# Chunked attention behind a channel attention: partition halves hold a head pair instead of a chunk pair

## The diff under test

The column halves of the score tiles hold the two heads of a pair, for one chunk, in place of two chunks for four heads. The outputs then leave in channel order, and the output projection uses the plain 128x128 weights. Scores, maxima and values are cut to match. In TensorE's list `rb1` goes behind `k0` and `k1`, and `rb0` behind `wo0`; VectorE normalises the second half ahead of the mask rows and the statistics, and the first half behind the first projection's eviction.

```diff
-PLACE = {0: ["M", "rb1", "k0", "k1"], 1: ["A", "q0", "S", "q1", "V0"], 2: ["QA", "rb0", "wo0", "V1", "PM"],
+PLACE = {0: ["M", "k0", "k1", "rb1"], 1: ["A", "q0", "S", "q1", "V0"], 2: ["QA", "wo0", "rb0", "V1", "PM"],
          3: ["y0", "wo1", "y1"]}
 ORDER = [name for s in range(NQ) for name in PLACE[s]]
-LAST_BODY = ["rb1", "rb0", "wo0", "wo1"]
+LAST_BODY = ["rb1", "wo0", "rb0", "wo1"]
...
-        mrow = sb("mrow", [C, NP, CH])
+        mrow = sb("mrow", [C, HALF])
-        WOh, WOl = sb("WOh", [C, 4, C], F32R), sb("WOl", [C, 4, C], F32R)
+        WO = sb("WO", [C, C])
+        WOh, WOl = sb("WOh", [C, C], F32R), sb("WOl", [C, C], F32R)
-        Vz = sb("Vz", [C, 2, NP, H, 2, D])
+        Vz = sb("Vz", [C, 2, NC, HP, 2, D])
-        PT = sb("PT", [C, 2, 2, H, CH])
+        PT = sb("PT", [C, 2, CQ, HP, CH])
-        On = sb("On", [C, 2, 2, NP // 2, CH])
+        On = sb("On", [C, 2, HALF])
...
+            def exps(at, s, half):
                 n = NQ * at.par + s
-                j = NP * at.par + 2 * s + pp
                 past(act, sc_ready, at, 2 * NQ, 0, 2 * s + 2)
                 past(act, pv_done, at, NQ, 0, s - 1)
-                col = nb[:, 2 * NP * at.i + j:2 * NP * at.i + j + 1] if at.fixed() else nb[:, bass.ds(at.i * (2 * NP) + j, 1)]
-                for r in range(RG):
-                    nc.scalar.activation(PT[:, n % 2, pp, HR * r:HR * r + HR, :],
-                                         SC[r][:, QW * pp:QW * pp + QW].rearrange("p (h q) -> p h q", q=CH), ACT.Exp,
-                                         bias=col).then_inc(exp_done, 1)
+                for c in (2 * half, 2 * half + 1):
+                    j = NC * at.par + CQ * s + c
+                    col = nb[:, 2 * NC * at.i + j:2 * NC * at.i + j + 1] if at.fixed() else nb[:, bass.ds(at.i * (2 * NC) + j, 1)]
+                    nc.scalar.activation(PT[:, n % 2, c].rearrange("p (r a) q -> p r (a q)", r=RG), SC[:, :, C * c:C * c + C],
...
-                        o = Vz[rows, n, 4 * j:4 * j + 4, :, c, :]
-                        s = src[rows, :].rearrange("p (n h d) -> p n h d", n=4, d=D)
-                        bias = bv[rows, :].rearrange("p (h d) -> p h d", d=D)[:, None].to_broadcast([CH, 4, H, D])
+                        o = Vz[rows, n, 8 * j:8 * j + 8, :, c, :]
+                        s = src[rows, :].rearrange("p (n h d) -> p n h d", n=8, d=D)
+                        bias = bv[rows, :].rearrange("p (h e d) -> p e h d", e=2, d=D)[:, c, None].to_broadcast([CH, 8, HP, D])
                         ins = nc.vector.tensor_tensor(o, s, bias, ALU.add)
...
                 if back:
                     recips(before(at), 1)
                 maxima(at, 1)
+                if back:
+                    normalise(before(at), 1, at)
                 if more:
                     mask_rows(at)
                 if not at.first(-2):
                     norm(before(at))
                 if back:
-                    normalise(before(at), 1, at)
                     high_od(before(at), 1, at)
                 if not at.first(-2):
                     scale_out(before(at))
...
                     front(at, "V0")
                 recips(at, 0)
                 maxima(at, 3)
-                normalise(at, 0, at)
                 if back:
                     tail(at, 0)
+                normalise(at, 0, at)
                 if more:
                     front(at, "V1")
                     front(at, "PM")
...
                 if name in ("V0", "V1"):
-                    for t in range(4):
-                        c0 = HALF * int(name[1]) + C * t
-                        ins = pe.matmul(dst[:, C * t:C * t + C], G[:, c0:c0 + C], WQKV[:, 2, :], start=True, stop=True)
+                    for t in range(8):
+                        c0 = HALF * int(name[1]) + CH * t
+                        for e in range(2):
+                            ins = pe.matmul(dst[CH * e:CH * e + CH, CH * t:CH * t + CH], G[:, c0:c0 + CH],
+                                            WQKV[:, 2, :].rearrange("p (h e d) -> p e h d", e=2, d=D)[:, e], start=True, stop=True)
                 ins.then_inc(ready_sem(a, name), 1)
...
+            def slots(t, e):
+
+                return t.rearrange("p (a e) t -> p e a t", e=2)[:, e]
+
+            def tokens(s, c):
+
+                return slice(QC * s + CH * c, QC * s + CH * c + CH)
...
             def max_scores(at, s):
 
                 par = at.par
-                for c, r, o, k in tiles():
-                    pe.matmul(MX[r][o, :], indb[k, c, :],
-                              mbias[k, par, 2 * s:2 * s + 2, None, :].to_broadcast([KR, 2, HR, CH]), start=True,
+                for e, r, o, k in tiles():
+                    row = mbias[k, par, QC * (s % 2):QC * (s % 2) + QC].rearrange("p (c k) -> p c k", k=CH)
+                    pe.matmul(MX[r][o, :], indb[k, s // 2, :], row[:, :, None, :].to_broadcast([KR, CQ, 2, CH]), start=True,
                               stop=False, skip_group_check=True)
-                for pp in range(2):
-                    for c, r, o, k in tiles():
-                        cols = tokens(s, pp, c)
-                        ins = pe.matmul(MX[r][o, QW * pp:QW * pp + QW], qb[k, par, cols], Kz[par][k, :, cols], start=False,
-                                        stop=True, skip_group_check=True)
-                        if pp == 1 and c == 1:
+                for c in range(CQ):
+                    for e, r, o, k in tiles():
+                        ins = pe.matmul(MX[r][o, C * c:C * c + C], qb[k, par, tokens(s, c)],
+                                        slots(Kz[par][k, :, tokens(s, c)], e), start=False, stop=True, skip_group_check=True)
+                        if c == CQ - 1 and e == 1:
                             ins.then_inc(mx_ready, 1)
 
             def scores(at, s):
 
                 par = at.par
-                for pp in range(2):
-                    for c, r, o, k in tiles():
-                        cols = tokens(s, pp, c)
-                        pe.matmul(SC[r][o, QW * pp:QW * pp + QW], ks[k, par, cols], Qz[par][k, :, cols], start=(pp == 0),
-                                  stop=False, skip_group_check=True)
+                for c in range(CQ):
+                    for e, r, o, k in tiles():
+                        pe.matmul(SC[o, r, C * c:C * c + C], ks[k, par, tokens(s, c)], slots(Qz[par][k, :, tokens(s, c)], e),
+                                  start=(c == 0), stop=False, skip_group_check=True)
...
-                for pp in range(2):
-                    p = 2 * s + pp
-                    past(pe, exp_done, at, 4 * NQ, 0, 4 * s + 2 * pp + 2)
-                    for h in range(H):
-                        gg, hh = h % 4, h // 4
-                        c0 = HALF // 2 * hh + CH * (p % 4)
-                        pe.matmul(PVb[32 * gg:32 * gg + 32, c0:c0 + CH], Vz[:, par, p, h].rearrange("p c d -> p (c d)"),
-                                  PT[:, n % 2, pp, h], start=True, stop=True, tile_position=(0, 32 * gg))
+                for c in range(CQ):
+                    if c % 2 == 0:
+                        past(pe, exp_done, at, 4 * NQ, 0, 4 * s + c + 2)
+                    c0 = QC * (s % 2) + CH * c
+                    for h in range(HP):
+                        pe.matmul(PVb[32 * h:32 * h + 32, c0:c0 + CH], Vz[:, par, CQ * s + c, h].rearrange("p e d -> p (e d)"),
+                                  PT[:, n % 2, c, h], start=True, stop=True, tile_position=(0, 32 * h))
...
                 for pp in range(2):
                     part = (2 * s + pp) % 4
-                    for gg in range(4):
-                        rhs = PT[:, n % 2, pp].rearrange("p (a g) q -> p g a q", g=4)[:, gg]
-                        ins = pe.matmul(DN[32 * gg:32 * gg + 32, 0:2 * CH], gather[:, part], rhs, start=(part == 0),
-                                        stop=(part == 3), tile_position=(0, 32 * gg))
+                    for h in range(HP):
+                        ins = pe.matmul(DN[32 * h:32 * h + 32, 0:2 * CH], gather[:, part], PT[:, n % 2, 2 * pp:2 * pp + 2, h],
+                                        start=(part == 0), stop=(part == 3), tile_position=(0, 32 * h))
                 ins.then_inc(pv_done, 1)
...
                 for part in range(4):
-                    ins = pe.matmul(dst[:].rearrange("p (a n q) -> p n a q", a=2, q=CH)[:, part], scatter[:, part], rcs[:],
-                                    start=(part == 0), stop=True, skip_group_check=True)
+                    ins = pe.matmul(dst[:, C * part:C * part + C], scatter[:, part], rcs[:], start=(part == 0), stop=True,
+                                    skip_group_check=True)
                 ins.then_inc(ready_sem(body_at, f"rb{j}"), 1)
...
-                for c in range(2):
-                    for hh in range(2):
-                        w = 2 * c + hh
-                        high, low = (t[:, j, hh].rearrange("p n q -> p (n q)") for t in (Odh, Odl))
```

(122 more changed lines are left out.)

## What the kernel has to compute

```python
def _chunk_attn(q, k, v, masks, W_in, b_in, W_out, b_out):   # q = k = v = g (ctx_4096)
    qh, kh, vh = (proj(t, W, b) for ...)                      # (N, 16 chunks, 64, 8 heads, 16)
    scores = jnp.einsum('bnqhd,bnkhd->bnhqk', qh, kh) * scale
    scores = scores + jnp.where(km > 0, 0.0, NEG)
    attn = jax.nn.softmax(scores, axis=-1)
    out = jnp.einsum('bnhqk,bnkhd->bnqhd', attn, vh).reshape(N, T, C)
    out = out @ W_out.T + b_out
    return out.transpose(0, 2, 1) * masks
out = _chunk_attn(g, g, g, ...) + Y                           # Y = L0(x, g)
mu, var = mean and variance over the tokens
return (out - mu) * rsqrt(var + EPS)
```

## The kernel as it stood

| What | Value |
| --- | --- |
| Median of three runs | 548.25 us |
| The profiled execution's own time | 543.69 us |
| Its span | 541.8 us |
| TensorE products | 472.2 us busy (87%) |
| VectorE | 347.2 us busy (64%) |
| GpSimd | 277.6 us busy (51%) |
| ScalarE | 240.9 us busy (44%) |
| Chain that ended last | TensorE 63%, VectorE 21%, issue 9%, ScalarE 4% |

### Its profile

How to read it: one execution, slowest core, us unless ns; L and a number is a source line. 1 busy time by engine, 2 the same in 40 slices (tenths; PEclk the granted TensorE clock), 3 DMA queues, 4 the chain that set the end, 5 groups by cost and what they waited for, 6 DMA issues and landing times.

```text
span 541.8 us, 17297 instructions
## 1 busy us (share of the span) xinstructions
PE 472.2 (87%) x6580; PEld 342.2 (63%) x6580; DVE 347.2 (64%) x637; ACT 240.9 (44%) x578; POOL 277.6 (51%) x261
## 2 busy tenths in 40 slices
PE   3689999898949989989898998989899998989992
PEld 1466677576736767757676775767676676767661
DVE  5626767576735766666676666677676467766656
ACT  2436463535425435363543536354454535445340
POOL 8043647356354464736636473654647366364551
PEclk9879999899988989999999999999999899999998
DMA  7464433435423353353535335353543425333112
GB/s 257 126 189 107 148 64 119 147 71 203 92 81 132 85 194 60 117 156 87 180 82 189 64 116 155 86 180 84 183 81 124 135 79 187 85 105 73 61 51 106
DMA packets 23637, 65.56 MB, mean 121 GB/s; under 512 B 6320, under 2 KB 6576, under 8 KB 23600
## 3 DMA queue, kind: packets, MB, share of 16 engines
q1 hardware_dynamic: 23600, 65.02, 40.9%
HBM read 44.03 MB, written 8.39 MB: 97 GB/s over the span
## 4 chain that ended last, share of the span: by engine, by line
PE 63%; DVE 21%; issue 9%; ACT 4%; DMA 1%; DVEq 0%; POOL 0%; ACTq 0%; SPq 0%; POOLq 0%
PE sc L861 8%; PE pv L884 7%; PE dn L896 6%; PE misc L808 5%; PE misc L819 5%; DVE rc L672 4%; PE misc L767 4%; PE sc L869 4%; DVE nmx L666 3%; PE misc L923 3%; PE misc L769 3%; DVE stats L607 3%; PE misc L768 3%; DVE Vz L657 3%; PE misc L925 3%
## 5 line engine op out<-in xcount | busy, mean ns | idle before, releaser
L384 POOL TENSOR_TENSOR mex<-nmx,i2b 128x512 bf16<-128x512 bf16 x128 | 133.8, 1067 | 224.7 <-DVE nmx L666 216.3
L512 ACT ACTIVATE PT<-sc,nb 128x256 f32<-128x256 f32 x256 | 104.0, 477 | 163.7 <-PE sc L869 163.7
L666 DVE TENSOR_REDUCE nmx<-mx 128x8 bf16<-128x512 f32 x128 | 82.2, 683 | 62.4 <-PE mx L850 62.4
L861 PE MATMUL sc<-Qz,ks 64*64 64x256 f32 x1024 | 73.0, 402 | 7.0 <-issue 7.0
L861 PEld LDWEIGHTS sc<-Qz,ks 64*64 64x64 f32 x1024 | 34.2, 138 | 30.0 <-issue 22.2
L391 POOL TENSOR_TENSOR R<-R,Y 128x512 f32<-128x512 f32 x30 | 43.3, 1442 | 13.4 <-DVE R L590 12.6
L590 DVE SCALAR_TENSOR_TENSOR R<-misc,first,maskb 128x512 f32<-128x512 f32 x30 | 22.6, 752 | 43.0 <-PE misc L925 38.1
L767 PE MATMUL misc<-Gh,Wh 128*128 128x512 f32 x60 | 30.6, 510 | 20.7 <-DVE On L683 20.3
L884 PEld LDWEIGHTS pv<-PT,Vz 128*32 128x32 f32 x2048 | 33.1, 113 | 24.3 <-issue 18.1
L657 DVE TENSOR_TENSOR Vz<-misc,bv 64x512 f32<-64x512 f32 x64 | 43.5, 680 | 4.2 <-PE misc L819 2.7
L884 PE MATMUL pv<-PT,Vz 128*32 128x64 f32 x2048 | 44.1, 228 | 2.0 <-ACT PT L512 2.0
(11 more groups left out here) (103 smaller groups left out, 937.0 us busy)
## 6 DMA issues: line engine op xcount, KB each, us to landing
G<-g_in SPq DMA_DIRECT2D x16, 512.0 KB, 3.3
XT<-xT_in SPq DMA_DIRECT2D x16, 512.0 KB
GT<-gT_in SPq DMA_DIRECT2D x16, 512.0 KB
X<-x_in SPq DMA_DIRECT2D x16, 512.0 KB, 4.7
Qz<-qs SPq DMA_DIRECT2D x128, 64.0 KB, 2.4
maskb<-mask_in SPq DMA_DIRECT2D x16, 512.0 KB, 4.1
y_out<-R SPq DMA_DIRECT2D x15, 512.0 KB, 2.7
Kz<-kb SPq DMA_DIRECT2D x128, 32.0 KB, 2.0
```

The lines of the kernel that those rows point to most:

```text
L384: nc.gpsimd.tensor_tensor(mex[:, n % 2, r], nmx[:, n % 2, r, :, None].to_broadcast([C, 2 * HR, CH]), i2b[:, None, :].to_broadcast([C, 2 * ...
L512: nc.scalar.activation(PT[:, n % 2, pp, HR * r:HR * r + HR, :], SC[r][:, QW * pp:QW * pp + QW].rearrange("p (h q) -> p h q", q=CH), ACT.Ex ...
L666: nc.vector.tensor_reduce(nmx[:, n % 2, r, :], MX[r][:].rearrange("p (h k) -> p h k", k=CH), AX_X, ALU.max, negate=True).then_inc(mx_taken, 1)
L861: pe.matmul(SC[r][o, QW * pp:QW * pp + QW], ks[k, par, cols], Qz[par][k, :, cols], start=(pp == 0), stop=False, skip_group_check=True)
```

## Measured

Run time went up by 1.4%.

Twenty runs of each kernel gave a median of 547.4 us after (542.8 to 552.3) and 550.2 us before (535.5 to 559.0). The ratio of after to before is 1.0145, with a 95% interval of 1.0092 to 1.0197. This ratio compares only the runs of each kernel close to its fastest, so the spread of before, from 535.5 us on, makes it larger than the medians would. By either the change is within 2%; the forecast gain isn't there. The profiled execution took 547.12 us, its span is 545.2 us.

A forecast was written before the change was run, and what follows sets the result against it. TensorE, busy 87% of the span, was taken to bound the steady state. Projections 23 plus waits 20 less finer cut 22 gave 21 us gained from 548.25: likeliest 527 us, range 506 to 546.

The forecast's parts named there:

- the output projections: Two per batch item: from twelve products of 256 columns (1.51 us) to three of 512 (0.75 us), saving about 23 us.
- the finer cut: Scores, maxima and value projections in more, smaller products on TensorE: 1.4 us added an item, 22 us in 16 items.
- 20 us of its waits: TensorE's waits for VectorE's normalising (20.3 us) and the reciprocals (10.5 us): reordering would win back 20 of 31 us.
- the step from the sum over the products to the time: TensorE bounds the steady state, so shortening its list or waits should shorten the kernel, unless another engine comes next.
- The strongest way to the other side: Weight loads don't overlap: 32 score products take 1.8 us a stage, 58 us lost; chance of over 2% slower 0.12.
- The estimate of 1.1 us: Time for a stage's 32 score products after the cut, against 0.91 us for the 16 before.

## Afterwards

### Why the prediction was wrong

The prediction was 527 us, a gain of 21: TensorE's list would get 23 us shorter by the output projections and 22 longer by the finer cut, and 20 us of its waits would go.

What fails is the step from the sum over the products to the time. That sum priced each product where it runs and left out what the longer list does to TensorE's loop over pairs of items. With the finer cut a pair has about 2,150 products and weight loads in the trace (records, below), from 1,640. The loop then stalls at each of its five returns to its start (TensorE stands idle with no wait that the profile knows), 10.2 us a return in all, and the whole list is fetched anew each time: between 220 and 480 us the changed kernel fetched 42 packets of instructions, the kernel before none. The cost is shown by one run: with TensorE's list written out for all 16 items, and nothing else changed, the changed kernel takes 496.4 us instead of 547.4. The same edit makes the kernel before only 13.6 us faster, against the 548.25 us first measured (to 534.7). This is the main cause of the measured outcome: the change removes 38.3 us of TensorE's work and waits (534.7 to 496.4, both without the loop), and its stalls at the loop's return take 51 us, where those of the kernel before took some 10 to 16 (534.7 against its medians of 544.3 on the same chip and 550.2 in twenty runs).

That it is the list's length, and neither layout nor order, was shown by cutting only the score products of the kernel before in two, which makes about 1,900 records: it stalls at all five returns and takes 578.4 us. Cutting the maxima and values too gives 589.9 us. The clue was on the page before: one idle time of 7.0 us put down to "issue", at the loop's first return, and 29 packets of instructions. The prediction gave it no term; with the runs behind it, it says that the list was already near what TensorE keeps.

Of the Trainium skill, the page "Runtime: NRT & Kernel Launch", section "Instruction fetch mechanics", states that a taken branch whose target isn't held stalls until it is fetched, and that straight code is fetched ahead; the runs agree, with five stalls in the loop and none written out. It states blocks of 16 KiB; the trace has 0.48 MB in 29 packets, 16.6 KB each. It gives 2048 instructions as TensorE's store; here a loop of about 1,900 records, some 1,990 with the waits and register instructions in the trace, already stalls at every return, so that as the limit for a loop the figure is a little too high.

The other steps:

- The strongest way to the other side was named as weight loads that don't overlap, 563 us. That didn't happen: the 32 score products of a stage take 0.92 us instead of the 16's 0.91. The estimate of 1.1 us, and with it the 22 us for the finer cut, was too high: where they run, the scores cost 0.01 us a stage, the second value projection about 0.09 us an item (1.08 us to the next product instead of 0.99), and the first none.
- The output projections were to give 23 us. The first of an item is about 0.75 us shorter, as forecast, but its stage isn't: 7.50 us instead of 7.34 to 7.42, with a new wait of 0.48 us of the broadcast for ScalarE's eviction in it. The second shortens its stage by 0.46 us. Layout, cut and projections together gain 5.3 us, where the forecast had 23 - 22 = 1: both terms were far too high, and only by luck do these two errors largely offset each other.
- The waits were to give 20 of 31 us. The new order alone gave 33.0 us with the list written out, 25 with the loop. The step was right in kind and too careful: the waits for the normalising and the reciprocals (33 us in the written-out kernel) go and some 8 us of new ones come, which leaves 25. About 5 us more are the clock's: three items of the written-out kernel before took 32.7 us instead of 31.1, since the granted clock fell to 0.95 behind the wait for the normalising, and none does with the new order. The last 3 us weren't isolated.

Why some returns stall and others don't while the list has the same length isn't settled. The kernel before had one stalled return of five in its trace, the first; the new order alone two, the second and the fourth. The times of before on one chip lie at 535, 544, 551 and 558 us, steps of about one stall. None to three stalled returns would fit them, but this isn't shown, since only one execution of the kernel before has a trace.

### What to carry to other kernels

A product cut finer can cost nothing where it runs and still cost the gain: count an engine's records per turn of its loop before and after, and look for idle time named "issue" that comes with the loop's period and for more instruction packets. If the list is near its limit, write out that engine's list (the others may keep their loops) or make the turn shorter. And shortening one product of a list gives its time back only as far as the next one's bank is free by then.

### What the runs showed of the hardware

- A return of TensorE's loop that stalls has the turn's list fetched anew (9 packets for 1,640 records), costs 6 to 8 us of idle time, and 8.5 to 10.4 us in all in the kernel before, the new order alone and the changed kernel, since the granted clock falls (0.67 over 282 to 292 us in the changed kernel) and the first products behind it run in part at the lower level.
- A turn of about 1,640 records stalls at some returns, one of about 1,900 at each. Where the shorter list doesn't stall, it is held whole: in the kernel before, no instruction packet came from 220 to 480 us. Written out, the 16 items of the changed kernel came in 68 packets with no stall at the scores.
- 64x64 products of 128 columns in four parts of the array cost the same per column as those of 256: 32 in 0.92 us, 16 in 0.91.
